# Token rows of 304 floats in place of 289, and scatters without holds

## The diff under test

The row in `slot_rows` and in the `rows` buffers grows from 289 to 304 floats (1216 bytes), with zeros in the 15 new columns, set by four memsets at the start. To make room, the transposed logits `logits_t` lose their own buffer and are put into partitions 32 to 63 of `raw`; TensorE transposes them there with another block of the identity, and the first copy of the logits waits until the shared weights have left `raw`. The three holds between the scatters are gone.

```diff
-ROW = D + 1 + E
+USED = WCOL + E
+ROW = 16 * -(-USED // 16)
...
-            logits_t = sb_first("logits_t", [E, PAIR], F32)
...
+        logits_t = raw[E:2 * E, 2, 0:PAIR]
...
                 for t in range(GT):
-                    if t == 1:
-                        hold(actl_ready, 2 * (2 * g + 2))
-                    elif t == 2 and g < GROUPS - 1:
-                        hold(h3_ready, 2 * g + 3)
-                    elif t == 3 and g < GROUPS - 1:
-                        hold(actl_ready, 2 * (2 * g + 3))
                     for k in range(K):
                         pool.indirect_dma_start(
...
-                    last = nc.tensor.transpose(xt[:, t * E:t * E + E], logits_t[:, t * P:t * P + P], ident[0:E, 0:E])
+                    last = nc.tensor.transpose(xt[:, t * E:t * E + E], logits_t[:, t * P:t * P + P], ident[E:2 * E, E:2 * E])
...
                 if p > 0:
                     sc.wait_ge(lg_ready, p)
-                av(logits_t[:, :], gb[LOGIT_ROW:GATE_COLS, 0:PAIR], ACT.Copy).then_inc(lt_ready, 1)
+                else:
+                    sc.wait_ge(wl_ready, 3)
+                av(logits_t, gb[LOGIT_ROW:GATE_COLS, 0:PAIR], ACT.Copy).then_inc(lt_ready, 1)
...
+            for n in range(SLOTS):
+                const(v.memset(rows[n][:, :, USED:ROW], 0.0))
...
-                v.tensor_tensor(rows[slot][:, :, WCOL:ROW], sel[:, :, :],
+                v.tensor_tensor(rows[slot][:, :, WCOL:USED], sel[:, :, :],
...
-                              row_in[buf][:, :, TOK:ROW]).then_inc(meta_taken, 1)
+                              row_in[buf][:, :, TOK:USED]).then_inc(meta_taken, 1)
```

More of the change, by code:

```diff
@@ L1027, in _ @@
             const(v.tensor_copy(first_row[:, :], first_row_f[0:1, :]))
+            for n in range(SLOTS):
+                const(v.memset(rows[n][:, :, USED:ROW], 0.0))
+            v.memset(seen[:, :], 0.0).then_inc(seen_ready, 1)
             assert n_const[0] == DVE_CONSTS
-            v.memset(seen[:, :], 0.0).then_inc(seen_ready, 1)
             def settled(sm, value, n=0):
@@ L1403 @@
 SETUP_DVE = 8
-DVE_CONSTS = 11
+DVE_CONSTS = 15
 _INS = ["L0_attn_x", "L0_attn_W_in", "L0_attn_b_in", "L0_attn_W_g", "L0_attn_b_g", "L0_attn_W_out", "L0_attn_b_out",
```

## What the kernel has to compute

```python
xn = layernorm(x)                                   # 8192 tokens x 256
s = recurrence(xn, W_in, b_in, W_g, b_g, W_out, b_out)
w, idx = gate(xn, wg)                               # 4 of 32 experts for each token, E = 32
pos = (cumsum(one_hot(idx)) * one_hot(idx)).sum(-1) - 1
dest = where(pos < cap, idx * cap + pos, E * cap)   # cap = 1280
xe = xn[buf_tok].reshape(E, cap, 256)               # buf_tok: the token of each slot
h = silu(xe @ w1) * (xe @ w3)
y = zeros.at[buf_tok].add((h @ w2) * buf_w)
z = silu(xn @ sw1) * (xn @ sw3) @ sw2               # the shared expert
out = x + s * silu(y + z)
```

## The kernel as it stood

| what | before |
|---|---|
| time, median of 3 runs | 1132.87 us (1132.42 to 1133.86) |
| the profiled execution's own time | 1129.11 us |
| its span in the trace | 1127.3 us |
| PE (TensorE) busy | 965.3 us, 86% |
| DVE (VectorE) busy | 812.7 us, 72% |
| POOL (GpSimd) busy | 745.7 us, 66% |
| ACT (ScalarE) busy | 599.7 us, 53% |
| L543, the scatters, on POOL | 255.1 us in 256 instructions |
| mean traffic of the DMA engines | 163 GB/s |

### Its profile

How to read it: one execution, slowest core, us unless ns; L and a number is a source line. 1 busy time by engine, 2 the same in 40 slices (tenths; PEclk the granted TensorE clock), 3 DMA queues, 4 the chain that set the end, 5 groups by cost and what they waited for, 6 DMA issues and landing times.

```text
span 1127.3 us, 29972 instructions
## 1 busy us (share of the span) xinstructions
PE 965.3 (86%) x7997; PEld 939.7 (83%) x7997; DVE 812.7 (72%) x2699; ACT 599.7 (53%) x1315; POOL 745.7 (66%) x600
## 2 busy tenths in 40 slices
PE   5779878879895099999999999999999999999800
PEld 4768768768885099999999999999999999999800
DVE  6687787787786067777777777777777777777658
ACT  5777778778884044444444444444444444444333
POOL 1277777777777536666666767657657667676785
PEclk8899999999998599999999999999999999999955
DMA  9233434333345468778777779788887888887579
GB/s 309 74 126 139 142 136 143 139 140 136 140 145 187 147 154 165 164 154 167 159 162 159 143 171 179 142 174 174 151 185 143 178 165 179 165 170 149 68 244 368
DMA packets 157611, 184.08 MB, mean 163 GB/s; under 512 B 19273, under 2 KB 147314, under 8 KB 157554
## 3 DMA queue, kind: packets, MB, share of 16 engines
q0 software_dynamic: 55936, 79.89, 36.9%
q1 hardware_dynamic: 100992, 103.50, 30.4%
q10 hardware_dynamic: 626, 0.01, 0.0%
HBM read 85.63 MB, written 101.35 MB: 166 GB/s over the span
## 4 chain that ended last, share of the span: by engine, by line
PE 71%; DVE 10%; issue 8%; ACT 6%; DMA 3%; POOL 2%; SPq 0%; POOLq 0%; DVEq 0%; ACTq 0%
PE h L650 13%; PE h L652 13%; PE h L651 13%; PE yb L670 7%; PE yb L669 7%; PE yb L668 7%; PE xt L634 6%; DVE s_all L1399 2%; POOL slot_rows L543 2%; DVE s_all L1396 2%; DMA x_all<-L_attn_x 2%; DVE raw L1149 1%; DVE raw L1140 1%; ACT rows L843 1%; PE ls L707 1%
## 5 line engine op out<-in xcount | busy, mean ns | idle before, releaser
L650 PE MATMUL h<-xh,w_hl 128*128 (+1 forms) x1392 | 409.7, 294 | 2.5 <-DVE xl L1121 2.5
L652 PE MATMUL h<-xl,w_hl 128*128 (+1 forms) x1392 | 395.2, 284 | 0.0
L651 PE MATMUL h<-xh,w_hl 128*128 (+1 forms) x1392 | 393.4, 283 | 0.0
L543 POOL DMA_INDIRECT slot_rows<-rows,dest_idx x256 | 255.1, 997 | 111.2 <-issue 73.8
L559 POOL DMA_INDIRECT y_sum<-rows,y_idx x128 | 204.3, 1596 | 180.3 <-DMA y_sum<-yw,y_idx 97.1
L915 ACT ACTIVATE acth<-act 128x256 fp32r<-128x256 f32 x348 | 125.9, 409 | 310.7 <-PE yb L670 305.8
L650 PEld LDWEIGHTS h<-xh,w_hl 128*128 128x128 f32 x1392 | 265.1, 190 | 4.2 <-issue 3.1
L651 PEld LDWEIGHTS h<-xh,w_hl 128*128 128x128 f32 x1392 | 265.2, 190 | 0.0
L652 PEld LDWEIGHTS h<-xl,w_hl 128*128 128x128 f32 x1392 | 264.9, 190 | 0.0
L1134 DVE TENSOR_TENSOR actl<-act,acth 128x256 fp32r<-128x256 f32 x348 | 132.4, 422 | 145.7 <-ACT acth L915 144.2
L668 PE MATMUL yb<-w_hl,acth 128*128 128x256 f32 x696 | 196.3, 282 | 5.2 <-DVE actl L1134 2.7
(11 more groups left out here) (217 smaller groups left out, 1513.1 us busy)
## 6 DMA issues: line engine op xcount, KB each, us to landing
rows<-slot_rows SPq DMA_DIRECT2D x143, 289.0 KB, 3.8
raw<-L_ffn_w SPq DMA_DIRECT2D x96, 256.0 KB, 4.1
slot_rows<-rows SPq DMA_DIRECT2D x32, 289.0 KB, 3.4
x_all<-L_attn_x SPq DMA_DIRECT2D x16, 512.0 KB, 6.0
y_sum<-yw SPq DMA_DIRECT2D x32, 256.0 KB, 2.1
out<-s_all SPq DMA_DIRECT2D x32, 256.0 KB, 6.2
slot_rows<-rows,dest_idx POOLq DMA_INDIRECT x256
w_hl<-y_sum POOLq DMA_DIRECT2D x12, 256.0 KB, 7.3
```

What stands on the lines that cost most here:

```text
L543: pool.indirect_dma_start(slot_rows, bass.IndirectOffsetOnAxis(dest_idx[slot][:, t, k:k + 1], 0), rows[slot][:, t, :], None, bounds_check= ...
L650: mm(out, high, xh[:, k, cols], start=(k == 0), stop=False)
L651: mm(out, low, xh[:, k, cols], start=False, stop=False)
L652: ins = mm(out, high, xl[:, k, cols], start=False, stop=(k == KD - 1))
```

## Timing with the edit

Run time stayed within half a per cent, up by 0.47%.

The change made the kernel slower by about half a per cent: 1137.91 us (median of 10 runs, 1134.84 to 1141.78) against 1132.36 us for the kernel before (10 runs, 1130.14 to 1135.01), a ratio of 1.0047 with a 95% interval of 1.0031 to 1.0064. That is 5.55 us between the medians. The two profiled executions lie further apart, 1138.55 and 1129.11 us, and their spans 9.4 us, so what separates them has to be sorted into what belongs to the change and what belongs to the one execution. The profiled execution of the kernel before, 1129.11 us, is shorter than all ten of its timed runs.

The account below looks back on a forecast made before the run. The prediction took POOL, issuing scatters back to back, to bound the scatter phase, the only place the change could move the end. Sum: 1132.9 - 1 (holds) - 0.4 (last landing) = 1131.5 us, range 1122 to 1138.

Parts of the forecast that it names:

- The step that failed: Whole kernel: only the scatter phase's end on POOL can move the end; TensorE, busy 200.00 of 200 us later, waits for no row.
- The scatters: Scatter phase on POOL: each step works on 128 rows whatever their width, staying at 0.98 us plus a 0.30 us gap.
- The rival: Scatter phase on POOL: step goes by bytes, 5.2% more over 240 scatters, 12 us, giving 1145 us; slower overall had chance 0.19.
- The holds: Three waits between scatters on POOL: removing them gives back at most about 4 us, counted as 1 us.
- The alignment in DRAM: Transfers behind the scatters: may get shorter, but POOL never waits for them; only the last landing counts, 0.4 us taken off.
- The logits' new place and the four memsets: Logits' move and small memsets at the start: should hide behind other waits, with no term in the sum.

## Afterwards

### Why the prediction was wrong

**The main cause.** TensorE runs the expert phase, the second phase, 0.9% slower, because the wider row buffers pushed its activations to other addresses: they now begin at the same remainder modulo 1024 bytes as the weights, and began 128 bytes away from it before. A pair of token tiles (256 rows of an expert) takes 4.750 us instead of 4.709 us, and from its first transposition to its last the phase takes 675.43 us instead of 669.60 us. These 5.83 us are, within the spread of the runs, the whole difference of the medians, 1137.91 - 1132.36 = 5.55 us. With all of the change in place and 128 empty bytes behind the row buffers the kernel took 1131.56 us, 0.9991 of the kernel before (0.9974 to 1.0008); with nothing of the change but its unlucky remainder, by another order of the buffers, the kernel before took 1138.90 us, 1.0049 (1.0030 to 1.0068). So it is the activations' place that costs the time; that their place against the weights is what counts, and not their own addresses, is argued, as the weights lay at the same addresses in all kernels.

**The step that failed** was the first sentence of the prediction: "The scatter phase ends on the descriptor-issuing engine POOL, and only there can this change move the end." The expert phase was ruled out because TensorE is busy there in 200.00 of 200 us and waits for no row. That shows that TensorE has no wait there that faster rows could take away; it does not show that TensorE's own pace is fixed. The same window, busy for 200 us both times, held 1702 matmuls before and 1687 after. The forecast was 1131.5 us, and no term of its sum had a place for a slower TensorE. The measured time, 1137.91 us, is inside the range that was given (1122 to 1138), but for none of the reasons that were given for its upper end.

**The scatters: right.** The forecast kept the step of POOL at 0.98 us and 0.30 us of gap whatever the width of a row. After the change the 256 scatters took 978, 982 and 1348 ns (shortest, median, longest), against 979, 982 and 1343 ns. The rival, a step that goes by bytes and costs 12 us, fell with that: 5.2% more bytes left no mark on it.

**The holds: right in kind.** They were counted as worth 1 us, and at most 4. Taken out of the kernel before by themselves they moved its last scatter from 385.44 to 385.49 us, and its time was 1.0011 of the kernel before (0.9992 to 1.0030). The gaps that ended on a hold were the same 0.30 us as the others, so removing the holds gave nothing.

**The alignment in DRAM: right that hardly anybody waits for it.** Wide rows do shorten some transfers: stores of zero rows land in 2.8 us instead of 3.4 us (median), and in 3.5 us again with narrow rows in DRAM under the wide layout. But the last scatter, for which the forecast took off 0.4 us, took 2.52 us to land instead of 2.58 us, and in the expert phase TensorE doesn't wait for the DMA engines. Narrow rows in DRAM under the wide layout on the chip left the expert phase at 675.42 us.

**The logits' new place and the four memsets: right, with what the runs can tell.** They are in the changed kernel with 128 empty bytes behind the row buffers, which is level with the kernel before.

The two profiled executions overstate the change. Of the 9.4 us between their spans, 4.1 us were there when the expert phase began; 2.3 us of those were there at the first scatter, behind setup matmuls on TensorE that ran slower: a run of four took 1.87 us in some executions and 1.02 us in others. With wide rows both paces occurred, and the slow one also with nothing of the change. Reading the cause from this pair of traces by the first difference one meets would have led to the setup.

The Trainium skill has two statements near this. The Trainium skill's page "TensorE: Matmul & The Clock Gate", in "Step-by-step: what each phase is for", says that TensorE reads the streamed and the loaded operand through two independent ports, so that loading the next weights takes no bandwidth from the running matmul. The Trainium skill's page "SBUF — State Buffer", in "SBUF: two separate sides", says that on the engines' side only the port pair shared by VectorE and GpSimd causes contention and that TensorE never waits on anyone. Neither names the address of a buffer, and here it matters: with the same instructions at the same granted clock of 1.00, the down matmuls, the expert's last matrix, follow one another by 118.7 or 120.0 ns, by where the activations lie. That the two reads of TensorE itself get into each other's way would fit the runs, but none of them shows it by itself.

### What to carry to other kernels

A phase that is bound by one engine without a gap is not a constant: before calling it out of reach, ask whether the change moves the buffers that engine reads, and after the run compare how many instructions it gets done in the same window, not only how busy it is. In this kernel a buffer that grows shifts the buffers laid out behind it; here 128 empty bytes took back the whole loss. When a change bundles several edits, a period that repeats to some 10 ns tells within one profile which edit it follows, where the medians need many runs.

### What the runs showed of the hardware

- TensorE's spacing of 128 x 256 matmuls with fp32 weight loads between them depended on where the activations lie: 120.0 ns between the matmuls of an expert's last matrix (the down matmuls) where weights and activations begin at the same remainder modulo 1024 bytes, 118.6 to 118.7 ns where they are 128 bytes apart. With the activations of this stage alone apart, the period of a pair of token tiles lies between (4.727 us, against 4.750 and 4.705 to 4.709 us). Only the distances 0 and 128 bytes were tried, and always with the weights at the same addresses; whether the distance or the activations' own addresses count, whether 1024 or a smaller power of two is the modulus, and what the mechanism is, stays open. In the changed kernel with the holds put back the down matmuls stand at 120.0 ns whether the blocks read begin at the same remainder or 512 bytes apart; if the distance counts, that points to a smaller modulus.
- The slower spacing was measured in the expert phase. In the first phase, from 60 to 200 us, both kernels began 950 matmuls, and TensorE has waits there in which a slower spacing can hide (116.48 of 140 us busy after, 115.77 before). Whether it costs anything in that phase stays open.
